# Graph network kernel: the first layer's aggregation on one column group of TensorE, or on two in turn

**Trace summary.** One profiled execution on the slowest core, in us unless ns is written; L12 is line 12 of the kernel. 1 busy time (PEld: TensorE's weight loads), 2 busy tenths in 40 slices (PEclk: granted clock), 3 DMA queues, 4 the chain that ended last, 5 costly groups with the idle time before them and its releaser, 6 DMA issues.

```text
span 23088.4 us, 333343 instructions
## 1 busy us (share of the span) xinstructions
PE 18604.0 (81%) x78695; PEld 14859.5 (64%) x78695; DVE 9984.0 (43%) x32936; ACT 5383.0 (23%) x14575; POOL 17025.2 (74%) x15630
## 2 busy tenths in 40 slices
PE   8999999877777766666666788888888888888887
PEld 5777777677777765555555566666666666666666
DVE  7888888533333336666665222222222222222221
ACT  5666666300000002222222111111111111111111
POOL 6777777577777757777775588888888888888883
PEclk9999999755555555665556555555555555555555
DMA  2111111111111112222222233333333333333332
GB/s 47 27 27 27 27 27 27 19 17 17 17 17 17 17 17 40 40 40 40 40 40 34 43 46 47 46 47 46 47 46 47 46 47 47 46 47 46 47 46 39
DMA packets 2130039, 832.39 MB, mean 36 GB/s; under 512 B 1625283, under 2 KB 1958404, under 8 KB 2129206
## 3 DMA queue, kind: packets, MB, share of 16 engines
q0 software_dynamic: 850000, 260.20, 14.2%
q1 hardware_dynamic: 1280006, 571.83, 10.2%
HBM read 757.72 MB, written 72.70 MB: 36 GB/s over the span
## 4 chain that ended last, share of the span: by engine, by line
POOL 38%; PE 24%; issue 21%; DMA 13%; DVEq 1%; DVE 1%; POOLq 1%; ACT 1%; SPq 0%; ACTq 0%
POOL xs L546 23%; POOL back L560 15%; PE ps L621 12%; DMA back<-comb,back_idx 8%; DMA xs<-rows,idx 4%; PE ps L744 4%; PE ps L633 3%; PE ps L608 2%; DVEq L1495 1%; PE ps L910 1%; DMA target_logit<-stat 1%; PE ps L674 0%; PE ps L683 0%; DVE junk L1422 0%; PE ps L789 0%
## 5 line engine op out<-in xcount | busy, mean ns | idle before, releaser
L546 POOL DMA_INDIRECT xs<-rows,idx x9375 | 9159.4, 977 | 3529.5 <-issue 2647.3
L560 POOL DMA_INDIRECT back<-comb,back_idx x3125 | 4904.4, 1569 | 961.6 <-issue 961.6
L546 POOL DMA_INDIRECT xs<-in_x,idx x3125 | 2950.4, 944 | 1282.7 <-issue 1236.7
L1603 DVE TENSOR_TENSOR arena<-arena,idx 128x640 f32<-128x640 int32 x625 | 515.9, 825 | 6521.8 <-PE ps L887 6521.8
L705 PE MATMUL ps<-onehot,arena 128*128 128x64 f32 (+1 forms) x12500 | 2747.1, 417 | 626.8 <-DVE arena L1359 626.8
L705 PEld LDWEIGHTS ps<-onehot,arena 128*128 128x128 f32 (+1 forms) x12500 | 2630.3, 325 | 777.9 <-DVE arena L1359 777.9
L621 PE MATMUL ps<-w,arena 65*128 65x256 f32 x6250 | 2897.0, 651 | 0.0
L621 PEld LDWEIGHTS ps<-w,arena 65*128 65x128 f32 x6250 | 1999.0, 332 | 653.0 <-DVE arena L1225 197.8
L867 PE MATMUL ps<-b,ones 1*128 1x64 f32 x6250 | 2138.8, 444 | 0.0
L866 PE MATMUL ps<-w,arena 128*128 128x64 f32 x6250 | 2049.2, 432 | 0.6 <-ACT arena L1108 0.6
L744 PE MATMUL ps<-ident,xs 128*64 128x128 f32 x6250 | 1399.4, 405 | 680.1 <-DMA xs<-rows,idx 678.4
(11 more groups left out here) (159 smaller groups left out, 23710.0 us busy)
## 6 DMA issues: line engine op xcount, KB each, us to landing
dst_row<-in_dst_tp SPq DMA_DIRECT2D x1250, 160.0 KB
arena<-in_src_tp SPq DMA_DIRECT2D x625, 320.0 KB
xs<-rows,idx POOLq DMA_INDIRECT x9375
arena<-in_featT SPq DMA_DIRECT2D x625, 80.0 KB
xs<-in_x,idx POOLq DMA_INDIRECT x3125
back<-comb,back_idx POOLq DMA_INDIRECT x3125, 3.1
idx<-in_src SPq DMA_DIRECT2D x2500, 2.5 KB
arena<-in_attrT SPq DMA_DIRECT2D x625, 40.0 KB
```

Source lines behind the costliest of these rows:

```text
L546: pool.indirect_dma_start(xs[:, slot, t * w:(t + 1) * w], None, rows[layer][:, :], bass.IndirectOffsetOnAxis(ap=idx[:, slot, t:t + 1], axi ...
L560: pool.indirect_dma_start(back[t][:, :], bass.IndirectOffsetOnAxis(ap=back_idx[:, slot, t:t + 1], axis=0), comb[:, slot, t * 32:(t + 1) * ...
```

**Starting point.**

| What | Value |
|---|---|
| Time, median of 3 executions | 23,035.97 us (23,011.63 to 23,043.29) |
| Time of the profiled execution | 23,090.25 us |
| Span of the profiled execution | 23,088.4 us |
| TensorE matmuls busy | 81% of the span |
| VectorE busy | 43% of the span |
| ScalarE busy | 23% of the span |
| GpSimd busy | 74% of the span |
| TensorE's granted clock, 200 to 4,000 us (first layer) | 1.00 |
| TensorE's granted clock, whole span | 0.614 |

**Task.**

```python
h = relu(edge_feat @ W1 + b1)                       # edges x 64
w = (h @ W2 + b2).reshape(e, 4, 8, 8)               # edges x 256
s_e, v_e = s[src], v[src]                           # gathered node rows, 32 numbers
m0 = ALPHA * (einsum('ei,eio->eo', s_e * sh0, w_000) + C110 * einsum('eim,em,eio->eo', v_e, sh1, w_110))
m1 = ALPHA * (einsum('ei,em,eio->eom', s_e, sh1, w_011) + einsum('eim,eio->eom', v_e * sh0, w_101))
out0 = segment_sum(m0, dst)
out1 = segment_sum(m1, dst)
```

**Patch.** The five matmuls of the aggregation write to two places in turn, partitions 0 to 55 and partitions 64 to 119 of the same PSUM bank; the output's partitions select the column half of the array. Matmuls 0, 2 and 4 add up in the first, 1 and 3 in the second. VectorE adds first one half and then the other into S, with a drain between them.

```diff
-            agg0_ps = bank(7)[0:56, 0:W]
+            agg0_ps = [bank(7)[0:56, 0:W], bank(7)[64:120, 0:W]]
...
                 for t in range(T):
-                    last = pe.matmul(agg0_ps, msg0[:, slot, t, :], onehot[:, oh, t, :], start=(t == 0), stop=(t == T - 1))
+                    last = pe.matmul(agg0_ps[t % 2], msg0[:, slot, t, :], onehot[:, oh, t, :], start=(t < 2), stop=(t >= T - 2))
                 last.then_inc(agg_mm[0], 1)
...
+            def add_halves(s, node):
+
+                v.wait_ge(agg_mm[0], past(s + 1))
+                win = S[0:56, bass.ds(node, W)]
+                v.tensor_tensor(win, agg0_ps[0], win, ALU.add)
+                v.drain()
+                v.tensor_tensor(win, agg0_ps[1], win, ALU.add).then_inc(added[0], 1)
+                v.drain()
...
-                        add(0, p, node, 56, agg0_ps)
+                        add_halves(p, node)
...
-                add(0, G - 1, base_of(G - 1), 56, agg0_ps)
+                add_halves(G - 1, base_of(G - 1))
```

More of the change, by code:

```diff
@@ L1298, in window @@
                         one_hot(0, wrel[:, :]).then_inc(onehot_ready[0], 1)
-                        add(0, s, node, 56, agg0_ps)
+                        add_halves(s, node)
                         wide_next()
```

**Forecast.** The prediction took TensorE to bound the first layer's loop at 6.66 us a turn; saving 0.32 us in each of 625 turns was put at 200 us, giving 22,836 us, range 22,780 to 23,010.

**Effect.** The kernel needs nearly the same time, 0.43% more.

The changed kernel took 23,128.07 us (median of 5 executions, 23,111.92 to 23,147.98) against 23,035.97 us (23,011.63 to 23,043.29). The ratio is 1.0043, with a 95% interval of 1.0029 to 1.0056: slower by about 0.4%, where a gain of 200 us had been forecast.

A forecast was written before the change was run, and what follows sets the result against it.

The forecast's parts named there:

- TensorE is the bound before the change: First layer's loop: the chain of waits holds only TensorE's matmuls, 1.25, 0.84 and 4.57 us, 6.66 us a turn.
- the two halves overlap and save 0.32 us, 0.5 at best: First layer's aggregation: three slots of 0.25 us replace five, 0.5 us less at best; 0.32 us a turn taken, 200 us.
- The rival without a gain: Aggregation: halves overlap in matmuls but not weight loads, leaving 0.13 us a turn, 80 us, or 22,955 us; same 0.15.
- VectorE waits 0.84 us a turn for TensorE: First layer: VectorE's wait counted as slack, so its turn becomes 6.66 - 0.84 + 0.21 = 6.03 us, off the path.
- the addition costs 206 ns: First layer: the change adds one more VectorE addition a turn, 206 ns.
- GpSimd caps the gain at 6.2 us a turn: First layer: five gathers of 0.94 + 0.30 us need 6.2 us a turn, so at most 0.45 us, 280 us, is won.
- it would be slower, about 23,130 us: TensorE: leaving the full array for two halves and returning costs 0.15 us a turn net, ending at 23,130 us; slower 0.08.

**Why the prediction was wrong.**

The main cause: the change shortened TensorE's part of a turn (640 edges; the first layer has 625 turns) by 0.43 us and lengthened VectorE's by 0.31 us, and VectorE had only about 0.115 us to spare. VectorE became the bound, and a turn of the first layer went from 6.645 to 6.84 us. Over 625 turns that is 121 us; the traces show the second layer starting 120.7 us later. VectorE's second addition alone, on the old single column group, delayed it by 117.4 us; with the halves but without the second addition it came 68.1 us earlier than before.

- **That TensorE is the bound before the change: right.** Before the products of each turn VectorE's queue loads a number into a register. Moving that load behind the products in the kernel before left the time as it was (ratio 0.9999, 0.9989 to 1.0008), though the same move took 0.59 us out of each turn of the changed kernel.
- **That the two halves overlap and save 0.32 us, 0.5 at best: right in kind, somewhat low.** Five matmuls in ten passes went from 1.25 to 0.82 us, 0.43 us or a third less. The guess was taken from the hidden layer, whose two matmuls lie on two row halves of the array and save 26%.
- **The rival without a gain, that the halves overlap in matmuls but not in weight loads: did not happen.** The loads filled 1.12 us a turn before (683.0 us over 612 turns) and fill 0.69 us after (420.2 us over 612 turns), so they overlap as well.
- **That VectorE waits 0.84 us a turn for TensorE, so that its own turn becomes 6.03 us and stays off the path: this step failed.** Of VectorE's 511.3 us of idle time over 611 turns the profile put 510.8 us down to TensorE's weights matmuls, and the forecast took all of it for slack. Some 0.725 us of the 0.84 was VectorE's own work, which does not count as busy: mainly a load of the window's base (the place in the table S where the 64 nodes of a turn begin) into a register, 0.31 us in the queue with 0.19 us of register work behind it, ahead of the first product of each turn. Only the rest, 0.115 us, was a wait. VectorE's real turn was 6.53 us before and 6.84 after; with the halves and one addition only, where TensorE had time left, the turn was measured at 6.53 us. The proof is the changed kernel with that load moved behind the products: the idle time fell from 0.725 to 0.11 us a turn, the kernel took 22,788.78 us against 23,061.74 us for the kernel before beside it (ratio 0.9878, 0.9861 to 0.9894), and 0.40 of TensorE's 0.43 us a turn came out as gain.
- **That the addition costs 206 ns: low.** With the drain that orders it behind the first one it takes 0.31 us; leaving it out of the changed kernel gave 188.8 us over 625 turns, 0.30 us each. With 0.115 us of slack, even 206 ns would have turned the gain into a loss of 0.09 us a turn.
- **That GpSimd caps the gain at 6.2 us a turn: right, though the change never got there.** With the load moved as well, GpSimd's gathers ran without a break at 6.25 us a turn.
- **That it would be slower, about 23,130 us, if changing between the full array and two halves cost TensorE more than the overlap gives: the time came out by luck, the reason did not.** TensorE's part got shorter by 0.43 us with the changes of layout in it.

The Trainium skill, page "TensorEngine Tiling (Array Packing)", section "Performance Considerations", says that tiling speeds up TensorE but not the emptying of PSUM, which may become the bottleneck after a speedup of four. The runs here agree that it can, at a speedup of 1.5 of one part: splitting the sum over two places in PSUM made the emptying longer by one addition on VectorE, 0.31 us a turn, and that addition is the loss.

Left open: what follows the first layer is the same code in all kernels, yet took 18,613 us (the changed kernel) to 18,696 us (the kernel before) in the profiled executions. So 120.7 us in the first layer stand beside 92 us in the medians. Part of the 83 us between the profiled executions may lie in their choice: that of the kernel before took 54 us more than its median. In the second layer they show 772 gathers before and 782 after in 1,000 us (4,600 to 5,600 us). Why they differ there, no run shows.

**What to carry to other kernels.**

Before idle time is counted as slack, look at what the engine's own queue does in it: the profile does not count register loads and branches as busy, and the engine that it names as the releaser is only the last one seen. Here it named TensorE for nearly all of 0.84 us a turn, of which VectorE's own queue filled all but 0.115 us. Sum a rival engine's turn with that time in it. When work moves from the bounding engine to another, check that the receiver's real slack is larger than the work moved, with its drain; here a slack of 0.115 us had to take 0.31 us. Put a register load where the engine still has issued work in hand: ahead of the products, with one instruction of 0.28 us left to run, VectorE idled 0.725 us a turn; with the load behind the products it idled 0.11 us.

**What the runs showed of the hardware.**

- Five f32 matmuls (128 rows, 56 columns of weights, 64 of data) took 0.82 us in turn on two column halves against 1.25 us on one group, 1.5 times as fast, with weight loads of a mean 206 ns against 212.
- Loading one number from SBUF into a register of VectorE's queue takes 0.31 us (median 305 ns over 2,500 loads of the changed kernel), but moving the load behind the products in the changed kernel brought the end of the first layer from 4,512.8 to 4,144.9 us, 367.9 us over 625 turns or 0.59 us each. The register work behind the load, 0.19 us, is most of the rest; what the last 0.09 us are is not shown. By then GpSimd was at its own limit, 6.25 us a turn, so 0.59 us is a lower bound.
- The Trainium skill, page "DMA: Bandwidth & Descriptors", section "Latency and other measured facts", gives about 600 ns as the floor of a tensor load, and does not say from which memory. For this load from SBUF the measurement decides: its own record is shorter, 299 ns at least and 305 ns in the median; only the whole detour, 0.59 us, is close to that figure.
